# Moving the second half of a layer normalisation from VectorE to ScalarE in a two-layer graph network

### Which function is being tuned?

```python
def _layernorm(x, axis=-1, eps=1e-05):
    m = jnp.mean(x, axis=axis, keepdims=True)
    v = jnp.var(x, axis=axis, keepdims=True)
    return (x - m) / jnp.sqrt(v + eps)

def _L0_gnn_ref(X, A, Wv, bv, aw, ab, Wk, bk):        # K = 3
    Xw = X @ Wv + bv
    sj = Xw @ aw[:d, 0];  si = Xw @ aw[d:, 0]
    e = jax.nn.leaky_relu(sj[:, None, :] + si[:, :, None] + ab[0], negative_slope=0.2)
    alpha_matrix = A * jnp.exp(e)
    transition = alpha_matrix / (jnp.sum(alpha_matrix, axis=-1, keepdims=True) + 1e-12)
    H = 0;  Xk = X
    for k in range(3):
        H = H + Xk @ Wk[k] + bk[k]
        Xk = jnp.einsum('bij,bjd->bid', transition, Xk)
    return jax.nn.relu(H)

def _L1_gnn_ref(x, adj_matrix, W_qk, W_v):            # ATT_DIM = 64
    q, k = jnp.split(jnp.einsum('bnd,ed->bne', x, W_qk), 2, axis=-1)
    v = jnp.einsum('bnd,ed->bne', x, W_v)
    scores = jnp.einsum('bnd,bmd->bnm', q, k) * inv_scale
    w = jax.nn.softmax(jnp.sum(scores * adj_matrix, axis=-1, keepdims=True), axis=1)
    return w * v

x = _layernorm(x + _L0_gnn_ref(x, adj, ...))          # this is x1
x = _layernorm(x + _L1_gnn_ref(x, adj, ...))
```

### What was edited?

ScalarE's `normalise_x1_act` takes a half h and is called twice: for half 0 where it was, and for half 1 right behind `qk_hi_copy(g, 0)`. VectorE's `normalise_x1`, which did half 1, is gone, and GpSimd's wait for it ahead of the remaining `a_lo` units too. TensorE's third and fourth transpose wait for ScalarE's count. Among ScalarE's copies of the next graph `xw_copy(4)` comes ahead of `a_hi_unit(8)`, and `a_hi_unit(9)` and `xw_copy(6)` stand behind the third and fourth `x1t_hi_copy`, ahead of `a_hi_unit(10)`.

```diff
                 if front and back:
-                    pool.wait_ge(x1_dve, nth(g, TPH, TPH))
                     for u in range(LO_LEFT, 12):
                         a_lo_unit(f, g, back, u)
...
-            def normalise_x1_act(g):
-                act.wait_ge(shift_done, nth(g, 2, 1))
-                for n in range(TPH):
+            def normalise_x1_act(g, h):
+                act.wait_ge(shift_done, nth(g, 2, h + 1))
+                for n in range(TPH * h, TPH * h + TPH):
                     nc.scalar.activation(xn[:, n, :], xn[:, n, :], ACT.Identity, bias=shift[:, n:n + 1],
                                          scale=rstd[:, n:n + 1]).then_inc(x1_act, 1)
...
                     if it == 5:
-                        normalise_x1_act(g)
+                        normalise_x1_act(g, 0)
...
                 qk_hi_copy(g, 0)
+                normalise_x1_act(g, 1)
                 if front:
                     xw_copy(f, g, back, 3)
+                    xw_copy(f, g, back, 4)
                     a_hi_unit(f, g, back, 8)
-                    xw_copy(f, g, back, 4)
-                    a_hi_unit(f, g, back, 9)
                     xw_copy(f, g, back, 5)
                 else:
                     v_copy(g, tail, 0)
                 x1t_hi_copy(g, 2)
                 x1t_hi_copy(g, 3)
                 if front:
+                    a_hi_unit(f, g, back, 9)
+                    xw_copy(f, g, back, 6)
                     a_hi_unit(f, g, back, 10)
-                    xw_copy(f, g, back, 6)
                     xw_copy(f, g, back, 7)
                     a_hi_unit(f, g, back, 11)
                 qk_hi_copy(g, 1)
...
-            def normalise_x1(g, n):
-                if n == TPH:
-                    dve.wait_ge(shift_done, nth(g, 2, 2))
-                V.tensor_scalar(xn[:, n, :], xn[:, n, :], rstd[:, n:n + 1], shift[:, n:n + 1],
-                                ALU.mult, ALU.add).then_inc(x1_dve, 1)
...
                 x1t_lo_part(g, 1)
-                for n in range(TPH, NT):
-                    normalise_x1(g, n)
...
-                pe.wait_ge((x1_act, x1_dve)[i // 2], nth(g, TPH, 2 * (i % 2) + 2))
+                pe.wait_ge(x1_act, nth(g, NT, 2 * i + 2))
```

### What does the profiler show before the change?

How to read it: one execution, slowest core, us unless ns; L and a number is a source line. 1 busy time by engine, 2 the same in 40 slices (tenths; PEclk the granted TensorE clock), 3 DMA queues, 4 the chain that set the end, 5 groups by cost and what they waited for, 6 DMA issues and landing times.

```text
span 714.4 us, 14831 instructions
## 1 busy us (share of the span) xinstructions
PE 675.2 (95%) x4844; PEld 634.4 (89%) x4844; DVE 449.3 (63%) x1360; ACT 351.0 (49%) x829; POOL 384.4 (54%) x435
## 2 busy tenths in 40 slices
PE   4899999999999999999999999999999999999690
PEld 4789998999889998999889998999989998999570
DVE  5643676577666676576675675676764776663455
ACT  2482377253852458343862648434772538422332
POOL 4199278634774277732875267841786347633201
PEclk8699999999999999999999999999999999999786
DMA  8235523526172451726153371725335261505031
GB/s 278 98 117 146 196 60 106 190 75 233 49 233 63 162 191 50 244 73 220 59 166 128 99 237 45 248 76 171 122 107 186 73 231 50 174 3 175 1 118 59
DMA packets 64699, 94.87 MB, mean 133 GB/s; under 512 B 5408, under 2 KB 31648, under 8 KB 64672
## 3 DMA queue, kind: packets, MB, share of 16 engines
q1 hardware_dynamic: 64672, 94.52, 40.7%
HBM read 86.11 MB, written 8.39 MB: 132 GB/s over the span
## 4 chain that ended last, share of the span: by engine, by line
PE 87%; DVE 5%; ACT 3%; issue 2%; POOL 1%; DMA 1%; SPq 0%; ACTq 0%; POOLq 0%; DVEq 0%
PE hop L909 9%; PE hop L910 9%; PE hop L860 9%; PE hop L862 9%; PE hop L861 8%; PE hop L911 8%; PE gen L860 6%; PE gen L862 6%; PE gen L861 6%; PE hop L1010 2%; PE si_b L1010 2%; PE si_b L1011 2%; PE hop L1011 2%; PE hop L954 2%; PE misc L860 2%; PE misc L862 2%
## 5 line engine op out<-in xcount | busy, mean ns | idle before, releaser
L366 POOL TENSOR_TENSOR a_lo<-m_unit,a_hi 128x512 fp32r<-128x512 f32 x128 | 163.6, 1295 | 40.2 <-ACT a_hi L482 29.2
L909 PE MATMUL hop<-y_cat,a_hi 128*128 128x258 f32 x512 | 145.0, 283 | 1.0 <-POOL a_lo L366 1.0
L910 PE MATMUL hop<-y_cat,a_hi 128*128 128x258 f32 x512 | 145.1, 283 | 0.0
L860 PE MATMUL hop<-z_cat,a_hi 128*128 128x256 f32 x512 | 144.8, 283 | 0.0
L862 PE MATMUL hop<-z_cat,a_lo 128*128 128x256 f32 x512 | 144.1, 281 | 0.0
L861 PE MATMUL hop<-z_cat,a_hi 128*128 128x256 f32 x512 | 144.0, 281 | 0.0
L911 PE MATMUL hop<-y_cat,a_lo 128*128 128x258 f32 x512 | 143.3, 280 | 0.0
L427 POOL TENSOR_TENSOR xn<-xw,xn 128x256 f32<-128x256 f32 x64 | 47.3, 739 | 95.5 <-ACT xw L573 95.5
L911 PEld LDWEIGHTS hop<-y_cat,a_lo 128*128 128x128 f32 x512 | 97.5, 190 | 0.0
L909 PEld LDWEIGHTS hop<-y_cat,a_hi 128*128 128x128 f32 x512 | 96.1, 188 | 1.5 <-issue 1.4
L910 PEld LDWEIGHTS hop<-y_cat,a_hi 128*128 128x128 f32 x512 | 96.7, 189 | 0.0
(11 more groups left out here) (151 smaller groups left out, 1464.0 us busy)
## 6 DMA issues: line engine op xcount, KB each, us to landing
m_unit<-adjT_dram SPq DMA_DIRECT2D x128, 256.0 KB, 5.3
stage<-adj_dram SPq DMA_DIRECT2D x128, 256.0 KB, 4.2
stage<-xT_dram SPq DMA_DIRECT2D x32, 256.0 KB, 5.3
xn<-x_dram SPq DMA_DIRECT2D x16, 512.0 KB, 4.6
out_dram<-v_sb SPq DMA_DIRECT2D x16, 512.0 KB, 3.2
xw<-Wk_dram SPq DMA_DIRECT2D x3, 256.0 KB, 4.8
xn<-bk_dram SPq DMA_DIRECT2D x1, 384.0 KB, 6.7
xn<-Wv_dram SPq DMA_DIRECT2D x1, 256.0 KB, 2.9
```

The costliest lines, as they stand in the source:

```text
L366: TT(a_lo[:, jt, cols], m_unit[:, u % MR, :], a_hi[:, jt, cols].bitcast(F32), ALU.subtract)\
L860: mm(o, l_hi, r_hi, start=first, stop=False)
L909: mm(o[:, 0:YL], a_hi[:, jt, rows], y_cat[:, jt, 0:YL], start=(jt == 0), stop=False)
L910: mm(o[:, 0:YL], a_hi[:, jt, rows], y_cat[:, jt, YL:2 * YL], start=False, stop=False)
```

### How fast was the old version?

| | |
|---|---|
| median of 3 runs | 712.77 us (706.66 to 715.16) |
| the profiled execution | 716.27 us, span 714.4 us |
| PE busy | 675.2 us, 95% |
| DVE busy | 449.3 us, 63% |
| POOL busy | 384.4 us, 54% |
| ACT busy | 351.0 us, 49% |
| chain that ended last | PE 87%, DVE 5%, ACT 3%, issue 2% |

### What did the forecast say?

The prediction took TensorE to bound the kernel where the change acts; 712.8 us plus seven slots of 0.9 us (6.3) gave 719.1, stated as 718.5 us, range 711.5 to 722.5.

### Did it help?

| | before | after |
|---|---|---|
| median of 15 runs | 712.73 us (706.66 to 715.16) | 717.72 us (712.91 to 719.89) |
| the profiled execution, its span | 716.27 us, 714.4 us | 717.72 us, 715.9 us |
| PE busy | 675.2 us | 676.0 us |
| DVE busy | 449.3 us | 438.0 us |
| ACT busy | 351.0 us | 365.0 us |

The account below looks back on a forecast made before the run.

Parts of the forecast that it names:

- TensorE bounds the kernel, so VectorE's and GpSimd's savings buy nothing.: Loop slot: TensorE busy 81.94 of 82.10 us, so the change can only remove 0.16 us a slot or open a wait.
- ScalarE's added 2.08 us, less 1.13 us in which it idles, comes out 0.95 us later at the second q/k split.: Between the q/k splits: four activations add 2.08 us, idle of 0.59 and 0.54 us absorbs part, second split about 0.95 later.
- TensorE slips in pieces: a little at the fourth transpose and the second q/k product, the rest at the score units.: TensorE in each overlapping slot: no slack at the seventh score product, so it slips by about 0.9 us in all.
- The reordered copies only change who waits inside the stretch, not its sum.: ScalarE between first and second q/k split: the new order of copies was claimed to leave the stretch's sum unchanged.
- Seven slots times 0.9 us, 6.3 us.: The seven slots where front and back overlap: 0.9 us lost in each, 6.3 us in all; the end unchanged.
- The step from 719.1 to the 718.5 us: Whole kernel: the sum of 719.1 us was lowered to 718.5 because the times before spread by over 1%.
- If TensorE's products have more slack than it seems, nothing slips.: Strongest opposing case: ScalarE's additions overlap better, score products have more slack, kernel stays about 711.5 us; no separate chance given.

### Why was the prediction right?

The main cause of the 5.0 us: four activations (2.08 us a slot) stand in ScalarE's list between the first q/k split and its copies of the third and fourth transpose of x1, and TensorE, nearly without a break before, now waits for them at two places. From the third transpose to the seventh score product it takes 10.61 us instead of 10.04, which over seven slots is 4.0 us of the 4.9 that the loop lost in the traces. With the very same activations moved ahead of the first q/k split, that distance was 10.04 us again, a slot of the loop 82.17 us in place of 82.86 (82.15 before), and the kernel as fast as before, within 0.3%.

- *"TensorE bounds the kernel, so VectorE's and GpSimd's savings buy nothing."* Right. VectorE is busy 11.3 us less, and the kernel is slower. Adding to the changed kernel a wait that put the start of GpSimd's remaining units off by about 6 us left its slot at 82.84 us.
- *"ScalarE's added 2.08 us, less 1.13 us in which it idles, comes out 0.95 us later at the second q/k split."* The mechanism was right, this term was too big. Between the starts of the first and the second split it was 9.97 us and is 10.53: 0.56 us more. The sum left out what overlap gives. Instructions of ScalarE that follow each other without a wait overlap: four activations took 2.08 us, two 1.09, so one more costs 0.50 us, not its own 0.59, and the four put what stands behind them off by 1.98 us. The idle time shown ahead of an instruction counts from the end of the one before it, so it doesn't hold the 0.1 to 0.2 us by which the two would have overlapped: 0.59 and 0.54 us were shown, and the shift that the two places could take up was about 0.77 and 0.65. By these, 1.98 - 1.42 = 0.56 us. The Trainium skill, "ScalarE: Activation LUTs", section "What ACT_TABLE_LOAD costs", gives about 280 ns plus 0.833 ns an element for an ACTIVATE with one pointer operand, 93 ns for each further one, and an overlap of about 93 ns; by it one of 256 elements with two would take an estimated 0.59 us and add 0.49. The trace agrees.
- *"TensorE slips in pieces: a little at the fourth transpose and the second q/k product, the rest at the score units."* Half right. About 0.26 us comes at the fourth transpose and 0.17 at the second q/k product, together with the slower restart of that product (0.33 us to its next row in place of 0.24) nearly all of the 0.57 us; the score units add nothing. When ScalarE starts the second split, TensorE's last product for it has ended only 0.04 us before, so both are late by the same amount, and it is paid once.
- *"The reordered copies only change who waits inside the stretch, not its sum."* This was wrong. With the activations where the change has them, but ScalarE's copies in the order of before, the splits lay 11.07 us apart in place of 10.53 and the slot was 83.24 us in place of 82.86: with an a_hi unit more ahead of the transposes' copies, TensorE waited up to 0.5 us for the second q/k product, and ScalarE then for TensorE. The new order saved 0.4 us a slot; without it the kernel took 719.8 us, 1.0100 of the kernel before.
- *"Seven slots times 0.9 us, 6.3 us."* The traces give 4.9 us: 0.5 to 0.6 us in each of six slots and 1.3 in one. In that one, of 83.50 us, VectorE waited 1.14 us for a tile of adj near its last score units, and the first hop product behind them waited 0.6 us for VectorE. A slot of 83.35 us also stands in the trace of the changed kernel with the wait added, and none over 82.5 us in the four traces of kernels that were as fast as before; with one trace each that doesn't show that the change makes such a slot likelier. That the medians too lie 5.0 us apart is in part luck, with an interval of 2.7 to 5.8 us. The step from 719.1 to the 718.5 us that I predicted had no row behind it.
- *"If TensorE's products have more slack than it seems, nothing slips."* That was so at half the dose: with two of the four tiles on ScalarE (1.09 us a slot) the slot was 82.16 us. This stretch takes up at least 1.0 us of added work of ScalarE and less than 2.0.

What I had not seen at all is what GpSimd's wait did. It looked like a pure loss. With VectorE normalising, the kernel with ScalarE's new order takes 712.75 us with that wait (0.9996 of the kernel before) and 721.57 us without (1.0129): beside GpSimd's units the four normalisations take 4.30 us in place of 1.38. The change may drop the wait only because no normalisation is left on VectorE. It did not make the forecast wrong, since in the changed kernel no normalisation of VectorE is left to meet GpSimd's units.

### What carries over to other kernels?

Where one engine is busy without a break, ask of moved work not how busy its new engine is but how late each of the items behind it in that engine's list will come, and what the bounding engine does just then: one step up or down in the list decided 4 us here (717.72 against 713.7). Give the list its dose by the gap that is there (two tiles cost 0.02 us a slot, four 0.71). And before a wait that looks needless is taken away, see what the two engines would do at the same time; a wait can pay by keeping two instructions apart, even where it orders no data.

### What did the runs show of the hardware that was not expected?

VectorE's tensor_scalar on fp32 tiles in SBUF (128x256) took 0.41 us alone and 1.37 us (median) while GpSimd ran tensor_tensor units of 128x512, whereas GpSimd's units went from 1.30 us to at most 1.34 beside them. VectorE's scalar_tensor_tensor of 128x512 with one operand in PSUM took its usual 0.74 us beside such a unit (at 179.21 us in the trace of the kernel where VectorE normalises without that wait; the unit ran from 178.34), and ScalarE's four normalisations took 2.08 us both while GpSimd worked without a break (176.65 us in the kernel before, GpSimd from 175.41) and with GpSimd idle (188.82 us in the kernel after). In the trace where they met, each of three normalisations started about 0.1 us behind a unit of GpSimd (183.55, 184.84 and 186.14 us; the units 183.47, 184.72 and 186.03) and ended 0.15 us behind that unit's end, as if it waited for the unit under way; the fourth, with no unit beside it, took 0.41 us. The Trainium skill, "SBUF — State Buffer", section "SBUF: two separate sides", says that VectorE in a 2-port mode and GpSimd share one pair of ports by an exclusive lock, which whichever starts first holds for the whole instruction, while ScalarE never waits on anyone. These rows agree with it: GpSimd's unit had started first each time, and VectorE lost each time. Which mode VectorE's instruction ran in, no row shows.
